# The diagonal mask of a causal attention loop: GpSimd selects on the exponentials in place of mask matmuls

### What is the reference?

```python
q = (h @ Wq + bq).reshape(B, S, H, hd).transpose(0, 2, 1, 3)      # S = 2048, H = 16, hd = 8
...
scores = jnp.einsum('bhqd,bhkd->bhqk', q, k) / hd ** 0.5
causal = jnp.tril(jnp.ones((S, S), dtype=bool))
scores = jnp.where(causal, scores, -jnp.inf)
attn = jax.nn.softmax(scores, axis=-1)
o = jnp.einsum('bhqk,bhkd->bhqd', attn, v)
```

### What does the change do?

The second pass writes the diagonal block unmasked. After the exponential, GpSimd sets to zero the elements whose key is later than the query, in place in `at.prob`, one select for each half of each group's last step. TensorE waits for both before the weighted values of that step. The mask of the first pass stays a matmul.

```diff
+            def mask_keys(i, g):
+                s = (g + 1) * span.steps(i) - 1
+                kk = i % 2
+                for j in range(2):
+                    pool.wait_ge(s2_read, ring.read_when(i, ring.place(i, (s, j))))
+                    block = at.prob[:, s % 4, j, kk, :].rearrange("p (a q) -> p a q", a=2)
+                    g_.affine_select(out=block, in_=block, compare_op=ALU.is_ge, fill=0.0, base=0, pattern=[[0, 2], [1, P]],
+                                     channel_multiplier=-1).then_inc(masked, 1)
...
                 for g in range(G):
                     group, tile = first_pass_of(i, g)
+                    if tri is not None:
+                        mask_keys(i, g)
...
                     if exists(tile):
                         split_max(group, tile)
...
-                diagonal = tri is not None and i in kts
...
-                                                    start=opening or not diagonal, stop=not diagonal)
-                            if closing and not diagonal:
+                                                    start=True, stop=True)
+                            if closing:
                                 last.then_inc(s2_ready, 1)
-                if diagonal:
-                    kk = len(kts) - 1
-                    for j in halves:
-                        nc.tensor.matmul(c.ps[:, ring.bank(i, place[j]), 2 * kk * P:(2 * kk + 2) * P], c.identb[:, :],
-                                         tri.key[:, :].unsqueeze(1).to_broadcast([P, 2, P]), start=False, stop=True).then_inc(s2_ready, 1)
 
             def weighted_values(s, i):
...
                 kts = span.key_tiles(i, u)
+                if tri is not None and i in kts:
+                    pe.wait_ge(masked, (i * G + g + 1) * 2)
```

More of the change, by code:

```diff
@@ L470, in attention_loop @@
     VL = KL
+    if tri is not None:
+        masked = c.sem("attn_masked")
     with nc.Block() as block:
@@ L713, in second_pass @@
                         pair = 2 * g + pp
-                        opening, closing = kk == 0 and pp == 0, kt == kts[-1] and pp == 1
+                        closing = kt == kts[-1] and pp == 1
                         for j in halves:
@@ L1170, in __init__ @@
         self.query = c.sb(ctx, "mask_by_query", [P, P], BF16)
-        self.key = c.sb(ctx, "mask_by_key", [P, P], BF16)
         nc = c.nc
@@ L1177, in _ @@
                 nc.gpsimd.memset(self.query[:, :], 0.0).then_inc(drawn, 1)
-                nc.gpsimd.memset(self.key[:, :], 0.0).then_inc(drawn, 1)
-                pool.wait_ge(drawn, 2)
+                pool.wait_ge(drawn, 1)
                 nc.gpsimd.affine_select(out=self.query[:, :], in_=self.query[:, :], compare_op=ALU.is_ge, fill=MASKED,
                                         base=0, pattern=[[-1, P]], channel_multiplier=1).then_inc(drawn, 1)
-                nc.gpsimd.affine_select(out=self.key[:, :], in_=self.key[:, :], compare_op=ALU.is_ge, fill=MASKED,
-                                        base=0, pattern=[[1, P]], channel_multiplier=-1).then_inc(drawn, 1)
-                pool.wait_ge(drawn, 4)
+                pool.wait_ge(drawn, 2)
 def l0_ffn(c, at, ins):
```

### Where does the old version spend its time?

One profiled execution on the slowest core, in us unless ns is written; L12 is line 12 of the kernel. 1 busy time (PEld: TensorE's weight loads), 2 busy tenths in 40 slices (PEclk: granted clock), 3 DMA queues, 4 the chain that ended last, 5 costly groups with the idle time before them and its releaser, 6 DMA issues. The chain is left out here.

```text
span 3917.9 us, 127868 instructions
## 1 busy us (share of the span) xinstructions
PE 3201.4 (82%) x54200; PEld 2084.5 (53%) x54200; DVE 2926.3 (75%) x3610; ACT 2528.6 (65%) x4873; POOL 601.5 (15%) x1574
## 2 busy tenths in 40 slices
PE   2999999479998897565764449999999999999638
PEld 1666666335555674122433326666666666666424
DVE  5999999458884113898353359999999999999653
ACT  1899999447777333432211229999999999999622
POOL 0010000011100000464004011111111111111220
PEclk7999999779999898899866769999999999999859
DMA  5000000310000000540008755555454545455410
GB/s 117 9 8 9 7 10 5 84 34 11 9 7 3 22 16 9 173 144 31 5 5 129 234 152 123 130 124 134 117 135 117 135 116 135 117 135 117 108 32 11
DMA packets 198682, 295.81 MB, mean 76 GB/s; under 512 B 93668, under 2 KB 128042, under 8 KB 197062
## 3 DMA queue, kind: packets, MB, share of 16 engines
q1 hardware_dynamic: 191478, 276.38, 28.3%
q10 hardware_dynamic: 2048, 6.29, 0.9%
q0 software_dynamic: 4592, 5.05, 0.6%
HBM read 225.51 MB, written 53.39 MB: 71 GB/s over the span
## 5 line engine op out<-in xcount | busy, mean ns | idle before, releaser
L890 ACT ACTIVATE channels_qk<-psum 128x512 f32<-128x512 f32 x3842 | 2061.1, 595 | 263.7 <-PE psum L716 189.6
L958 DVE TENSOR_REDUCE l2f_chunk_max<-psum 128x2 f32<-128x1024 f32 x1144 | 1324.8, 1217 | 76.3 <-PE psum L691 67.8
L958 DVE TENSOR_REDUCE chunk_max<-psum 128x2 f32<-128x1024 f32 (+2 forms) x832 | 916.8, 1156 | 112.2 <-PE psum L691 62.6
L691 PE MATMUL psum<-l2f_k_parts,l2f_q_parts 48*128 48x512 bf16 x2288 | 697.0, 388 | 42.5 <-DVE l2f_chunk_max L958 31.2
L737 PE MATMUL psum<-channels_qk,l2f_v_and_ones 128*9 128x128 f32 x17920 | 698.5, 274 | 14.1 <-issue 14.1
L716 PE MATMUL psum<-l2f_q_parts,l2f_k_parts 51*128 51x128 bf16 x8968 | 706.5, 218 | 0.4 <-ACT l2f_minus_max_rows L938 0.4
L691 PE MATMUL psum<-k_parts,q_parts 48*128 48x512 bf16 (+3 forms) x1664 | 424.5, 382 | 103.2 <-DMA q_parts<-q_rows_dram 73.6
L716 PEld LDWEIGHTS psum<-l2f_q_parts,l2f_k_parts 51*128 51x128 bf16 x8968 | 482.4, 94 | 30.7 <-ACT channels_qk L890 23.2
L737 PE MATMUL psum<-channels_qk,v_and_ones 128*9 128x128 f32 x12544 | 492.7, 275 | 0.6 <-ACT channels_qk L890 0.5
L716 PE MATMUL psum<-q_parts,k_parts 51*128 51x128 bf16 x6272 | 432.5, 218 | 31.1 <-DMA q_parts<-minus_max_rows 10.5
L737 PEld LDWEIGHTS psum<-channels_qk,l2f_v_and_ones 128*9 128x9 f32 x17920 | 386.0, 90 | 121.3 <-issue 23.7
(11 more groups left out here) (476 smaller groups left out, 3178.0 us busy)
## 6 DMA issues: line engine op xcount, KB each, us to landing
l2f_k_parts<-l2f_k_parts_dram SPq DMA_DIRECT2D x588, 192.0 KB, 3.8
l2f_v_and_ones<-expert_v_dram SPq DMA_DIRECT2D x144, 288.0 KB, 4.3
l1a_bc_rows<-ssm_rows_dram SPq DMA_DIRECT2D x32, 512.0 KB, 4.7
expert_v_dram<-l2f_v_and_ones SPq DMA_DIRECT2D x8, 1152.0 KB, 4.3
channels_qk<-ssm_rows_dram SPq DMA_DIRECT2D x16, 512.0 KB
l2f_q_parts<-l2f_gathered_q_parts SPq DMA_DIRECT2D x444, 16.0 KB
k_parts<-k_rows_dram ACTq DMA_DIRECT2D x32, 192.0 KB, 7.6
q_parts<-q_rows_dram SPq DMA_DIRECT2D x64, 96.0 KB, 2.5
```

Source lines behind the costliest of these rows:

```text
L691: last = nc.tensor.matmul(c.ps[:, 2 * (n % 2) + j, 0:width], at.q[64 * j:64 * j + ROWS, tile % SLOTS, pair, :], kx(tile)[64 * j:64 * j + R ...
L890: nc.scalar.activation(at.prob[:, s % 4, j, 0:kts, :].rearrange("p k q -> p (k q)"), c.ps[:, ring.bank(i, n), 0:kts * 2 * P], ACT.Exp, sca ...
L958: v.tensor_reduce(at.mx[:, 4 * g + 2 * pp:4 * g + 2 * pp + 2, chunk], c.ps[:, 2 * (n % 2):2 * (n % 2) + 2, 0:span.width(tile, chunk)], X, ...
```

### What were the times without the change?

| | before |
|---|---|
| time, median of 3 runs (lowest, highest) | 3931.2 us (3928.16, 3935.24) |
| time of the profiled execution | 3919.58 us |
| its span | 3917.9 us |
| busy over the span: PE, DVE, ACT, POOL | 82%, 75%, 65%, 15% |
| L725, mask matmuls of the transposed scores, from 801.8 to 1243.6 us | 128 |
| ScalarE waited for L725 (800 to 1250 us) | 40.7 us, 62 times |

### What was expected?

TensorE's stream sets the pace, busy 48.3 to 48.6 of each 50 us in the loop's second half. 64 pairs x 0.32 us give at most 20.5 us; three quarters, 15 us, leads to 3916 us, range 3908 to 3930.

### What happened to the run time?

About level: a run takes 0.32% less time than it did.

The kernel after takes 3917.28 us (3916.24 to 3924.93, 7 runs), the kernel before, on the same chip, 3932.07 us (3928.16 to 3935.77, 7 runs): a ratio of 0.9968, 95% interval 0.9956 to 0.9979, 14.8 us less. Measured again, against 19 new runs of the kernel before, it came to 3918.75 us and a ratio of 0.9974 (0.9962 to 0.9987). The kernel is faster, by 5 to 17 us, which is 0.1% to 0.4%.

A forecast was written before the change was run, and what follows sets the result against it.

The forecast's parts named there:

- The selects are off the path: At each diagonal step, two GpSimd selects of about 0.46 us each fit in the 1.74 us before TensorE needs them.
- the two exceptions: Where selects may be on the path: the very end of the loop, and first tiles with one or two steps per group.
- The other exception: In the first tiles, selects may come late because GpSimd must first finish the split of the maximum VectorE is late with.
- The danger named: Selects late at every diagonal stop TensorE some 0.6 us 64 times, 38 us: 3949 us; slower by over 0.2%, chance 0.12.
- A pair is worth 0.32 us of TensorE's stream: Two mask matmuls removed at each of 64 diagonal steps free 0.32 us of TensorE's stream, at most 20.5 us.
- Three quarters come through: Over the causal loop, 15 us of the at most 20.5 us given back is counted as gain.
- the two places where part would be lost: Part of the 20.5 us is lost in the first tiles and where VectorE, busy 44 to 46 of 50 us, nearly limits.

### Why was the prediction right, and which step of it was off?

The forecast was 3916 us, faster, by the sum: 64 pairs of mask matmuls at 0.32 us of TensorE's stream are 20.5 us; the selects that replace them cost nothing; three quarters of the 20.5 come through, 15 us. Measured were 3917.28 us against 3932.07, and 3918.75 against 3928.26 when it was repeated.

**The main cause.** TensorE's instruction stream set the pace in the later tiles, and 128 matmuls of a mask left it. The replacement on GpSimd is nearly free: with the mask matmuls and the selects both in the kernel it took 3928.12 us against 3930.92 (ratio 0.9995, 0.9986 to 1.0005), and the ten of the last twelve tiles of 128 queries that ran at the full clock took 310.09 us in both; with neither, the last twelve tiles took 367.79 us against 368.48 with the selects alone. So the gain is the matmuls', 8.8 us of the causal loop in the traces (means of 466.5 us over three traces with them and 457.7 over three without).

**The selects are off the path: right.** One was estimated at 0.46 us from selects of other widths and took 0.41; started back to back, two took 0.89. They were to end within the 1.74 us between a diagonal step's exponentials and its values; in the timeline after they end 1.46 us before the values. TensorE waited for them once, 0.7 us, at the very end of the loop, one of the two exceptions that the forecast made: from the last exponential to the last values 0.62 us, without selects 0.06. The other exception, selects that come late in the first tiles, did not show: the first four took 86.61 us with them and 86.58 without. The danger named, selects that come late at each diagonal and cost 38 us, did not come. Nor did they slow VectorE: over the thirteenth and fourteenth tile it was busy 68.84 us before and 68.83 after, with 16 selects more. The Trainium skill, on the page "SBUF — State Buffer" under "Who interferes with whom", says that a `tensor_reduce` on trn2 never contends with GpSimd for the ports they share; VectorE's work here is almost all such reductions, and the trace agrees.

**A pair is worth 0.32 us of TensorE's stream: right where nothing else is in the way.** With VectorE's maxima halved in both kernels, taking the pairs out shortened the thirteenth and fourteenth tile by 2.31 us for eight pairs, 0.29 us each. In the fifteenth the four pairs gave 1.30 us, the full 0.32 each, even with the full maxima.

**Three quarters come through: the step that was off.** In the traces 8.8 of 20.5 us did, 43%. The forecast named the two places where part would be lost, the first tiles and VectorE near its limit, and took both too lightly; it named no loss to the clock.
- The first four tiles hold a quarter of the pairs, 5.1 us, and gave back 1.0 us on average (87.0 to 86.0 us). TensorE is busy only 59 to 64 us of them, so its stream was not the limit for over a quarter of the time, and the busy share of the later tiles should not have been carried over to them. And the clock is at half for most of them, for a time that varies: the third tile of the kernel after took 18.94 us in one trace (granted clock 0.50, TensorE busy 18.75 us) and 16.67 in the other (0.91), a difference larger than what the four pairs of a tile could give.
- In the other twelve, 48 pairs or 15.4 us gave 7.7 us (376.16 to 368.48), so 7.7 us were missing. Nine of them ran at the full clock in every trace that was compared; there 36 pairs, 11.5 us, gave 6.5 us (273.29 to 266.81), and with VectorE's maxima halved in both kernels 9.25 us (270.67 to 261.42). So VectorE takes 2.8 us. In the thirteenth and fourteenth, 77.77 us became 77.43, while the matmuls' waits for VectorE went from 0.2 to 1.6 us; with VectorE relieved these waits were gone in both kernels and the two tiles gave 2.31 us. VectorE was already busy 44 to 46 of 50 us, so 0.3 us cut from TensorE brought it soon to a bank that VectorE had yet to free.
- The twelfth tile became 0.6 us longer instead of 1.3 us shorter, 1.8 us of the missing. A short stretch of half clock stands in it in all three traces without the mask matmuls and with full maxima; by the eighth tile of the kernel after, 26.28 us with such a stretch and 25.06 without, it costs some 1.2 us (an estimate for the twelfth).
- The last select takes 0.6 us.
- What is left, 2.3 us in the nine tiles at the full clock, is not settled. ScalarE's ring of three PSUM banks is a candidate, as the weight loads' waits for it grew from 5.9 to 8.5 us in the thirteenth and fourteenth tile. But the matmuls' own waits for it only went from 1.2 to 1.5 us, and with VectorE relieved they were 1.7 us in both kernels. No run relieved ScalarE.

That the medians still came within a few us of the forecast is partly luck: 15 us were forecast, and the medians gave 14.8 us first and 9.5 when repeated. Both lie above the loop's 8.8, which both intervals hold. What would make the medians larger than the loop's gain was not found; outside the loop the traces differ by more than that among themselves (2669.3 and 2683.6 us behind it for the same kernel).

### What carries over to other kernels?

Work taken from the busiest engine's stream is worth its full length only while the next engine has slack: with TensorE at 97% and VectorE at 90% in the later tiles, half of the cut came through over twelve tiles, and two of them gave back 0.34 of 2.56 us. Count the gain stage by stage, and expect little of those where the engine is idle over a quarter of the time or where its clock is at half for a time that varies from trace to trace.

Moving a small step to an idle engine is free if the order of the work already leaves time between producer and consumer. Measure that time in the timeline (here 1.74 us for a 0.41 us select), and look for the place where the pipeline drains, since there it is exposed.

### What did the runs show of the hardware that was not expected?

The tiles at the full clock repeat to within 0.1 us from trace to trace and from kernel to kernel (77.43 us in the kernel after, 77.42 without selects), while the same code behind the loop took from 2669.3 to 2686.6 us. A change of a few us is far better read from such stretches than from the time of the whole.

The granted clock went with the change in two places, but the runs do not show that the change moved it. In the first four tiles it was 0.56 to 0.63 in the four traces without mask matmuls and 0.66 to 0.70 in the four with them. In the twelfth tile it was 0.95 in three traces without them and 1.00 in three with them; but with VectorE's maxima halved it was 1.00 there without them too, and in the eighth tile it was 0.94 in both traces of the kernel before. The clock had two levels, and a granted clock of 0.95 is a stretch at 1.2 GHz within one at 2.4 GHz. What TensorE did just before does not tell the two cases apart. Two windows of 3 us at the start of the twelfth tile, in the kernel before and then in the kernel after:

```profile
1049.31:1052.31 3.00, 2.06 (x36) 1.04 (x36) 3.00 (x3) 2.38 (x6) 0.95 (x4) 1.00 0.00 0
1052.31:1055.31 3.00, 3.00 (x72) 2.01 (x64) 2.24 (x4) 2.27 (x6) 0.00 (x0) 1.00 0.02 6
```

```profile
1039.00:1042.00 3.00, 2.06 (x36) 1.03 (x36) 3.00 (x3) 2.38 (x6) 0.95 (x4) 1.00 0.00 0
1042.00:1045.00 3.00, 3.00 (x55) 2.00 (x50) 1.29 (x3) 1.49 (x4) 0.00 (x0) 0.51 0.02 6
```

TensorE is busy 2.06 of 3 us in both, and only then does the clock differ. The page "TensorE: Matmul & The Clock Gate" of the Trainium skill says in Part 1 that TensorE's clock follows how busy it has been. The trace agrees at the start of the loop, where TensorE had stood idle for 36 us and the granted clock was 0.50. That taking out matmuls lowered the clock in the twelfth tile is an inference; nothing was run to test it.
